# The mask of one key in a fused transformer block: from a small matrix product to an addition by VectorE

## The chip, the cores and the metric

The kernel runs on the 8 cores of one Trainium2 chip. Each core has its own engines: TensorE (PE in the profile, its weight loads PEld), VectorE (DVE), ScalarE (ACT), GpSimd (POOL) and SyncE (SP). The cores do not talk to each other; each computes 256 of the 2048 output rows. The metric is the device time in microseconds (us) of the slowest core.

## The reference

```
x = x + layernorm(attention_block(layernorm(x)))      # x: 4 x 512 x 128, float32
x = x + layernorm(ffn(layernorm(x)))

# attention_block, 16 heads of 64, S = 512 tokens:
q, k, v = LN_q(x) @ Wq + bq, LN_k(x) @ Wk + bk, LN_v(x) @ Wv + bv
scores  = q . k / sqrt(128)
mask    = triu(full((S, S), -999.0), k=S-1)           # one element: query 0, key S-1
p       = softmax(scores + mask)
h       = (p @ v) @ Wo + bo + x ;  out = gelu(LN(h) @ W1 + b1) @ W2 + b2 + h
# ffn: silu and gelu layers of width 512 with ternary weights
```

The mask has a single element that is not zero: query 0 may not see the last key. In this kernel a core has 256 of the 512 queries of one batch; the core that has query 0 has it on partition 0 of its first tile of 128 queries. For the other cores of the batch the mask value is zero, and they run the same instructions.

## The kernel before

The sixteen heads are worked off as eight pairs, j = 0 to 7. Per pair, the work is this:

- `keys(j)`, `queries(j)` (line 235): products that give the keys and queries of a pair. ScalarE rounds them (`kh`, `qh`), VectorE makes what the rounding left (`kl`, line 806; `ql`, line 811).
- `scores(j, t)` (line 300), for the two query tiles t = 0, 1: queries on the partitions, all 512 keys in a row, one PSUM bank for each head of the pair (banks `SC` and `SC + 1`). These scores are used for one thing only, the maximum of each row. Behind the scores of t = 0 stand two more products (line 303), with weights and columns from `mask_row`, which add the mask into the last two columns of each bank.
- `maxima(j, t)` (line 822): VectorE takes the negated maximum of each row of both banks. `scores(j, 1)` writes the same two banks, so it waits until `maxima(j, 0)` has read them (semaphore `max_made`), and `maxima(j, 0)` waits for the last product of `scores(j, 0)` (`sc_out`).
- `maxima_again(j)` (line 818, a small copy, a "CAST"), `turn_maxima(j)` (line 312, TensorE), `shift_rows(j)` (line 829, VectorE): the maxima are turned into a row and become `shift`.
- `shifted(j, g)` (lines 326 and 340): the scores again, transposed (keys on the partitions) and in split precision. Eight small products of `shifts(j)` (line 326) put the shift and the mask into the banks first; here the mask is part of `base` and `k_row`, and no part of the change.
- ScalarE: exp (line 626) and its rounding to half precision (`phi`, line 634). GpSimd: what the rounding left (`plo`, line 742). TensorE: `values` (lines 362 to 364); VectorE normalises (lines 834, 838); TensorE turns (line 392) and VectorE stores (line 844).
- `values_hi` (ACT, line 641) and `values_lo` (DVE, line 850) belong to the projection of v, eight tiles that are made in the prologue; `low_halves` (line 857) is a check of the later weights that VectorE fits in.

The order on every engine is written out by hand. In step i TensorE does

```
keys(i + 2); scores(i + 1, 0); shifted(i, 0); scores(i + 1, 1); shifted(i, 1); queries(i + 2)
values(i - 1, 0); turn_maxima(i + 1); turn_att(i - 2); values(i - 1, 1)
```

and VectorE does `maxima(i + 1, 0)`, `kl` of pair i + 2, `maxima(i + 1, 1)`, `maxima_again`, `low_halves`, `ql` of pair i + 2, `shift_rows(i + 1)`, then the output work of the pairs before. Every engine works its own list in order.

GpSimd fills `mask_row` at the start (lines 716, 728, 729), ahead of the splitting of weights and inputs (line 735).

Of the kernel before, what the change touches and what calls it, by code (L numbers as in the profile page):

```python
# [18 lines left out]
P = 128  # L19
CORES = 8  # L20
B, S, D = 4, 512, 128
# [3 lines left out]
H, HD = 16, 64  # L25
# [19 lines left out]
F32, F32R, F16 = mybir.dt.float32, mybir.dt.float32r, mybir.dt.float16  # L45
# [11 lines left out]
    _n += _count  # L57
VECTORS = tuple(VEC)

for _name in ("one_row", "last_key", "shift_base", "first_query", "mask_first", "mask_key"):  # L60
    VEC[_name] = (_n, 1)
    _n += 1
VCOLS = _n
# [9 lines left out]
A_B = range(2)  # L73
HALF = [slice(0, HD), slice(HD, P)]
# [5 lines left out]
SC = 4  # L80
# [10 lines left out]
def build(nc, a, out):  # L91
    with ExitStack() as stack:
        def tensor(name, shape, dt=F32):
            return stack.enter_context(nc.sbuf_tensor(name, shape, dt))

        def sem(name):
            return stack.enter_context(nc.semaphore(name))

        ps = stack.enter_context(nc.psum_tensor("ps", [P, 8, 512], F32))
# [14 lines left out]
        wfh = tensor("wfh", [P, FFN_GROUPS, 512], F32R)  # L114
        k_row = tensor("k_row", [P, S], F32R)
        base = tensor("base", [P, OWN_TOKENS])
        mask_row = tensor("mask_row", [P, P + 2], F32R)
        half = tensor("half", [P, 1])
        warm = tensor("warm", [P, 1])

# [15 lines left out]
        kh, kl = ([tensor(f"{n}{u}", [P, S], F32R) for u in range(SLOTS)] for n in ("kh", "kl"))  # L136
        qh, ql = ([tensor(f"{n}{u}", [P, OWN_TOKENS], F32R) for u in range(SLOTS)] for n in ("qh", "ql"))
# [28 lines left out]
                 "half_set ident_set constants_set neg_zeroed v_asked v_rooted z_made z_turned zk_made zq_made zkh_made zqh_made "  # L166
                 "zkl_made zql_made zv_made wkh_made wqh_made wkl_made wql_made ones_set bound_parts bound_out v_scales_set "
                 "v_out v_hi v_lo k_out q_out kh_made kl_made qh_made ql_made "
                 "sc_out max_twice max_made max_turned shift_made st_out exp_made phi_made phi_dve plo_pool plo_dve pv_out recip_made norm_made att_turned att_made "
                 "wfh_made xb_made steps h_out h_made hb2_made y_made y_turned yT_made m1_out m1_made m2_out lo_sized lo_turned lo_known a_made "  # L170
                 "x1_made z2_made z2_turned z2_hi z2_lo z2_joined gate_out up_out silu_made gated f_hi f_lo_pool f_lo_dve "
                 "g1_out g1_made g1_hi g1_lo_pool g1_lo_dve g2_out g2_made g2_hi g2_lo_pool g2_lo_dve o_out o_made res_made stored").split()
        s = {n: sem(n) for n in names}
        asked, rooted = ({k: sem(f"{n}_{k}") for k in NORMS} for n in ("asked", "rooted"))

        def col(name, n=0):
            at = VEC[name][0] + n
            return vec[:, at:at + 1]
# [4 lines left out]
        def tile(t):  # L183
            return slice(t * P, (t + 1) * P)
# [29 lines left out]
        with nc.Block() as block:  # L214
# [17 lines left out]
            def _(pe):  # L232
# [51 lines left out]
                def scores(j, t):  # L284

                    u = j % SLOTS
                    if t == 0:
                        pe.wait_ge(s["kh_made"], j + 1)
                        pe.wait_ge(s["qh_made"], j + 1)
                        if j == 0:  # L290
                            pe.wait_ge(s["constants_set"], 1)
                            pe.wait_ge(s["v_scales_set"], 1)
                        else:
                            pe.wait_ge(s["shift_made"], j)
                        if j >= 4:
                            pe.wait_ge(s["att_made"], j - 3)
                    else:
                        pe.wait_ge(s["max_made"], 2 * j + 1)
                    for h in A_B:
                        ins = pe.matmul(ps[:, SC + h, :], qh[u][HALF[h], tile(t)], kh[u][HALF[h], :], start=True, stop=t > 0)  # L300
                    if t == 0:
                        for h in A_B:
                            ins = pe.matmul(ps[:, SC + h, S - 2:S], mask_row[HALF[h], 0:P], mask_row[HALF[h], P:P + 2],  # L303
                                            start=False, stop=True)
                    ins.then_inc(s["sc_out"], 1)

                def turn_maxima(j):
# [118 lines left out]
                for bank in (ZT_DVE, ZT_ACT):  # L426
                    for t in range(KT):
                        if bank == ZT_DVE:
                            pe.wait_ge(s["z_made"], t + 1)
                        ins = pe.transpose(ps[:, bank, tile(t)], z[:, t, :], ident[:])  # L430
# [279 lines left out]
            @block.gpsimd  # L710
            def _(pool):
                pool.memset(half[:], -0.5).then_inc(s["half_set"], 1)
                for u in range(2):
                    pool.memset(neg[u][:].bitcast(F32), 0.0).then_inc(s["neg_zeroed"], 1)
                pool.memset(val[:, :, :, HD:V_LO].rearrange("p t h w -> p (t h) w"), 1.0).then_inc(s["ones_set"], 1)
                pool.memset(mask_row[:, 1:P + 1].bitcast(F32), 0.0)
                pool.wait_ge(s["given_in"], 16)
                pool.tensor_copy(ident_r[:], ident[:]).then_inc(s["ident_set"], 1)
                pool.wait_ge(s["half_set"], 1)
                pool.wait_ge(s["v_asked"], 2)  # L720
                pool.tensor_tensor(ry[:], rv[:], half[:].to_broadcast([P, KT + QT]), ALU.pow).then_inc(s["v_rooted"], 1)

                pool.wait_ge(s["z_made"], KT)
                pool.tensor_copy(k_row[:, 0:S - 1], col("one_row").to_broadcast([P, S - 1]))
                pool.tensor_copy(k_row[:, S - 1:S], col("last_key"))
                pool.tensor_copy(base[:, 1:OWN_TOKENS], col("shift_base").to_broadcast([P, OWN_TOKENS - 1]))
                pool.tensor_copy(base[:, 0:1], col("first_query"))
                pool.tensor_copy(mask_row[:, 0:1], col("mask_first"))
                pool.tensor_copy(mask_row[:, P + 1:P + 2], col("mask_key")).then_inc(s["constants_set"], 1)

                pool.wait_ge(s["zk_made"], 1)
                for w, hi, lo, hi_made, lo_made in ((wk, wkh, wkl, "wkh_made", "wkl_made"), (zk, zkh, zkl, "zkh_made", "zkl_made"),
                                                    (wq, wqh, wql, "wqh_made", "wql_made"), (zq, zqh, zql, "zqh_made", "zql_made")):
                    pool.wait_ge(s[hi_made], 1)
                    pool.tensor_tensor(lo[:], w[:], hi[:].bitcast(F32), ALU.subtract).then_inc(s[lo_made], 1)

                def probabilities_lo(j, g):
                    if j < LAST:
                        pool.wait_ge(s["phi_made"], 2 * j + g + 1)
                    else:  # L740
                        pool.wait_ge(s["phi_dve"], 1)
                    pool.tensor_tensor(plo[j % 2][:, g], p32[g][:], phi[j % 2][:, g], ALU.subtract).then_inc(s["plo_pool"], 1)  # L742

                for j in range(PAIRS):
                    probabilities_lo(j, 0)
                    if j < LAST - 1:
                        probabilities_lo(j, 1)

                def root(k):
                    pool.wait_ge(asked[k], 1)  # L750
                    pool.tensor_tensor(tr[k][:], trv[k][:], half[:].to_broadcast([P, QT]), ALU.pow).then_inc(rooted[k], 1)

                root("h")
                pool.wait_ge(s["y_made"], 1)
                pool.tensor_tensor(hb2[:], hid[:], row("b2").unsqueeze(1).to_broadcast([P, QT, D]), ALU.add)\
                    .then_inc(s["hb2_made"], 1)
                root("a")
                root("x")
                pool.wait_ge(s["z2_hi"], 1)
                pool.wait_ge(s["z2_lo"], 1)  # L760
                pool.tensor_tensor(z2T[:], z2h[:].bitcast(F32), z2l[:].bitcast(F32), ALU.add).then_inc(s["z2_joined"], 1)
                for name, src, hi, lo in (("f", f32, fh, fl), ("g1", g32["g1"], gh, gl), ("g2", g32["g2"], fh, fl)):
                    for o in POOL_LO[name]:
                        pool.wait_ge(s[f"{name}_hi"], o + 1)
                        pool.tensor_tensor(lo[:, o, :], src[:, o, :], hi[:, o, :].bitcast(F32), ALU.subtract)\
                            .then_inc(s[f"{name}_lo_pool"], 1)
                root("o")

            @block.vector
            def _(dve):  # L770
# [12 lines left out]
                for t in range(KT):  # L783
                    ins = dve.bn_stats(stat[:, t, :], x[:, t, :])
# [34 lines left out]

                def maxima(j, t):  # L820
                    dve.wait_ge(s["sc_out"], 2 * j + t + 1)
                    dve.tensor_reduce(neg[j % 2][:, t, :].rearrange("p (h w) -> p h w", h=2)[:, :, 0], ps[:, SC:SC + 2, :],  # L822
                                      AX, ALU.max, negate=True).then_inc(s["max_made"], 1)

# [177 lines left out]
def constants(core):  # L1002

    mask = MASK * ROOT if core % 2 == 0 else 0.0
    rounded = round(mask / 8) * 8
    own = {name: np.zeros(P, np.float32) for name in VEC if name not in VECTORS}
    for r in (0, HD):
        own["mask_first"][r] = mask
        own["mask_key"][r] = 1.0
    for r in range(0, P, 32):  # L1010
        own["one_row"][r] = 1.0
        own["last_key"][r:r + 3] = 1.0
        own["shift_base"][r] = P_SHIFT
        own["first_query"][r:r + 3] = P_SHIFT, rounded, mask - rounded
    return list(own.values())
# [44 lines left out]
```

## Time and profile before

| | |
|---|---|
| median of 3 runs | 113.07 us (113.02 to 113.2) |
| the profiled execution: its time | 113.02 us |
| its span on the slowest core (core 5) | 111.0 us |
| spans of the 8 cores | 109.4 to 111.0 us |
| granted TensorE clock, mean of a core | 0.979 to 0.993 |
| busy: PE, DVE, ACT, POOL | 83%, 73%, 61%, 45% of the span |

The span reaches from the first to the last instruction of a core; about 2.0 us of the time lie outside it. The profile is of core 5. Line numbers are those of the kernel before. Engine times are in microseconds from the start of the span.

### The profile page before, as it was taken

Reading aid. Unit: us, or ns where it says so; the run is one execution under the profiler, and the core shown is the slowest. Engines: PE = TensorE matmul, PEld = TensorE weight load, DVE = VectorE, ACT = ScalarE, POOL = GpSimd, SP = SyncE. Lnnn points to the kernel's source line nnn. Section 1 sums busy time; section 2 is a strip of 40 time slices with the busy share of each in tenths; the row PEclk is TensorE's granted clock in tenths of the full one; section 3 lists DMA queues with packets and bytes.
Section 4 is the critical chain, followed back from the end, with each engine's and each line's share of the span. In section 5 each row is a group of like instructions: output and inputs, shape, how many; then the busy total and the mean of one; then the engine's idle time right before and its main releaser. Section 6 shows DMA issues by size and latency. Waiting matters only on the chain.

```text
span 111.0 us, 2509 instructions; the slowest of 8 cores (109.4 to 111.0 us)
## 1 busy us (share of the span) xinstructions
PE 92.2 (83%) x1004; PEld 71.3 (64%) x1004; DVE 81.2 (73%) x174; ACT 67.6 (61%) x95; POOL 50.3 (45%) x48
## 2 busy tenths in 40 slices
PE   0098979799768799999999899988999979899920
PEld 0096533538447589697888878887848439789810
DVE  0067669799659989797979999798364753956962
ACT  4035865474996659697795959799006935852400
POOL 3045995000695545838386786270031222723520
PEclk9999999999999999999999999999999999999995
DMA  2999999940000000000000000000000000000001
GB/s 49 237 264 232 285 362 310 187 163 6 0 0 0 3 6 0 6 3 0 6 0 0 6 0 0 6 0 0 6 0 0 0 0 0 0 6 0 3 6 47
DMA packets 3180, 6.10 MB, mean 55 GB/s; under 512 B 352, under 2 KB 1120, under 8 KB 3168
## 3 DMA queue, kind: packets, MB, share of 16 engines
q1 hardware_dynamic: 2880, 5.77, 18.9%
q10 hardware_dynamic: 288, 0.16, 0.6%
q8 instruction: 9, 0.15, 0.6%
q14 instruction: 3, 0.02, 0.1%
HBM read 5.80 MB, written 0.13 MB: 53 GB/s over the span
## 4 chain that ended last, share of the span: by engine, by line
PE 52%; DVE 23%; ACT 7%; issue 6%; POOL 5%; DMA 4%; POOLq 1%; DVEq 0%; ACTq 0%
PE ps L340 9%; PE ps L235 5%; PE ps L416 5%; DMA given<-in_given 4%; DVE neg L822 4%; PE ps L300 4%; PE ps L281 3%; PE ps L326 3%; PE ps L362 3%; DVE val L850 3%; PE ps L363 2%; PE ps L364 2%; PE ps L509 2%; PE ps L515 2%; POOL plo L742 2%
## 5 line engine op out<-in xcount | busy, mean ns | idle before, releaser
L742 POOL TENSOR_TENSOR plo<-p,phi 128x1024 f16<-128x1024 f32 x14 | 30.0, 2140 | 25.9 <-ACT phi L634 23.8
L822 DVE TENSOR_REDUCE neg<-ps 128x2 fp32r<-128x1024 f32 x16 | 19.6, 1225 | 2.5 <-PE ps L303 2.3
L626 ACT ACTIVATE p<-ps 128x1024 f32<-128x1024 f32 x16 | 16.2, 1021 | 7.9 <-PE ps L340 7.9
L634 ACT ACTIVATE phi<-p 128x1024 f16<-128x1024 f32 x15 | 15.9, 1057 | 1.1
L362 PE MATMUL ps<-val,phi 128*128 128x65 f16 x112 | 11.7, 193 | 0.2 <-issue 0.2
L363 PE MATMUL ps<-val,phi 128*128 128x64 f16 x112 | 11.7, 194 | 0.0
L364 PE MATMUL ps<-val,plo 128*128 128x65 f16 x112 | 11.6, 192 | 0.0
L362 PEld LDWEIGHTS ps<-val,phi 128*128 128x128 f16 x112 | 10.3, 96 | 0.7 <-issue 0.3
L363 PEld LDWEIGHTS ps<-val,phi 128*128 128x128 f16 x112 | 10.3, 97 | 0.1
L364 PEld LDWEIGHTS ps<-val,plo 128*128 128x128 f16 x112 | 10.3, 99 | 0.0
L416 PE MATMUL ps<-given 128*128 128x128 f32 x31 | 5.4, 342 | 5.7 <-DMA given<-in_given 5.7
L340 PE MATMUL ps<-qh,kh 64*128 64x256 f32 x64 | 9.9, 305 | 0.0
L300 PE MATMUL ps<-kh,qh 64*128 64x512 f32 x32 | 7.9, 488 | 1.5 <-DVE neg L822 1.2
L340 PE MATMUL ps<-qh,kl 64*128 64x256 f32 x64 | 9.1, 279 | 0.0
L340 PE MATMUL ps<-ql,kh 64*128 64x256 f32 x64 | 9.1, 278 | 0.0
L281 PE MATMUL ps<-wv,zv 128*128 128x512 f32 x16 | 8.1, 609 | 0.8 <-DVE v_scales L869 0.8
L416 PEld LDWEIGHTS ps<-given 128*128 128x128 f32 x31 | 4.9, 183 | 5.7 <-DMA given<-in_given 5.7
L850 DVE SCALAR_TENSOR_TENSOR val<-ps,v_scales,val 128x512 f16<-128x512 f32 x8 | 5.9, 748 | 3.3 <-ACT val L641 3.1
L641 ACT ACTIVATE val<-ps,v_scales 128x512 f16<-128x512 f32 x8 | 5.5, 685 | 3.5 <-PE ps L281 3.2
L857 DVE TENSOR_REDUCE low_max<-wf 128x1 f32<-128x512 uint16 (+1 forms) x9 | 7.2, 797 | 0.0
L300 PEld LDWEIGHTS ps<-kh,qh 64*128 64x128 f32 x32 | 3.0, 183 | 6.4 <-issue 3.3
L420 PE MATMUL ps<-phi 128*128 128x512 f16 x31 | 7.0, 379 | 0.0
(170 smaller groups left out, 236.9 us busy)
## 6 DMA issues: line engine op xcount, KB each, us to landing
wf<-in_wf SPq DMA_DIRECT2D x11, 256.0 KB, 9.9
wqk<-in_wk SPq DMA_DIRECT2D x1, 512.0 KB, 6.2
wqk<-in_wq SPq DMA_DIRECT2D x1, 512.0 KB, 7.5
wv<-in_wv SPq DMA_DIRECT2D x1, 512.0 KB, 8.8
wo<-in_wo SPq DMA_DIRECT2D x1, 512.0 KB, 13.3
x<-in_x SPq DMA_DIRECT2D x1, 256.0 KB, 4.8
rows<-in_rows SPq DMA_DIRECT2D x1, 192.0 KB, 10.1
w1m<-in_w1m SPq DMA_DIRECT2D x1, 128.0 KB, 12.1
```

The lines of the kernel that those rows point to most:

```text
L281: pe.matmul(ps[:, value_bank(n), :], zv[:, tile(n // 2)], wv[:, n % 2 * 512:n % 2 * 512 + 512], start=True, stop=True).then_inc(s["v_out"], 1)
L300: ins = pe.matmul(ps[:, SC + h, :], qh[u][HALF[h], tile(t)], kh[u][HALF[h], :], start=True, stop=t > 0)
L340: ins = pe.matmul(ps[:, ST + 2 * g + h, t * OWN_TOKENS:(t + 1) * OWN_TOKENS], w[HALF[h], at], m[HALF[h], :], start=False, stop=(t, n) == ( ...
L362: pe.matmul(dst, ph, v[:, 0:V1], start=t == 0, stop=False)
L363: pe.matmul(dst[:, 0:HD], ph, v[:, V_LO:VW], start=False, stop=False)
L364: ins = pe.matmul(dst, pl, v[:, 0:V1], start=False, stop=t == KT - 1)
L416: pe.transpose(ps[:, WARM, 0:P], ident[:], ident[:])
L626: act.activation(p32[g][:].rearrange("p h t n -> p (h t n)"), ps[:, ST + 2 * g:ST + 2 * g + 2, :].rearrange("p b n -> p (b n)"), ACT.Exp, ...
L634: act.activation(phi[j % 2][:, g].rearrange("p h t n -> p (h t n)"), p32[g][:].rearrange("p h t n -> p (h t n)"), ACT.Copy).then_inc(s["ph ...
L742: pool.tensor_tensor(plo[j % 2][:, g], p32[g][:], phi[j % 2][:, g], ALU.subtract).then_inc(s["plo_pool"], 1)
L822: dve.tensor_reduce(neg[j % 2][:, t, :].rearrange("p (h w) -> p h w", h=2)[:, :, 0], ps[:, SC:SC + 2, :], AX, ALU.max, negate=True).then_i ...
L850: dve.scalar_tensor_tensor(at[:, :, V_LO:VW], ps[:, value_bank(n), :].rearrange("p (g w) -> p g w", w=HD), v_scales[:, 0:1], at[:, :, 0:HD ...
```

## The change

The two products of line 303 go, and with them the tile `mask_row`, its memset and its two copies on GpSimd, one column of constants, and the wait of `scores(0, 0)` for the constants. `scores(j, 0)` now ends with the second product of line 300. In their place VectorE, in `maxima(j, 0)`, first adds a column of the constants (the mask value on partition 0, zero elsewhere) to column 511 of both banks, 128 partitions by 2 elements read from PSUM and written back to PSUM, then waits for its own addition (semaphore `masked`), then takes the maximum as before. That is once per pair, eight times in all.

```
-                            pe.wait_ge(s["constants_set"], 1)
                             pe.wait_ge(s["v_scales_set"], 1)
...
                     for h in A_B:
-                        ins = pe.matmul(ps[:, SC + h, :], qh[u][HALF[h], tile(t)], kh[u][HALF[h], :], start=True, stop=t > 0)
-                    if t == 0:
-                        for h in A_B:
-                            ins = pe.matmul(ps[:, SC + h, S - 2:S], mask_row[HALF[h], 0:P], mask_row[HALF[h], P:P + 2],
-                                            start=False, stop=True)
+                        ins = pe.matmul(ps[:, SC + h, :], qh[u][HALF[h], tile(t)], kh[u][HALF[h], :], start=True, stop=True)
                     ins.then_inc(s["sc_out"], 1)
...
-                pool.memset(mask_row[:, 1:P + 1].bitcast(F32), 0.0)
...
-                pool.tensor_copy(base[:, 0:1], col("first_query"))
-                pool.tensor_copy(mask_row[:, 0:1], col("mask_first"))
-                pool.tensor_copy(mask_row[:, P + 1:P + 2], col("mask_key")).then_inc(s["constants_set"], 1)
+                pool.tensor_copy(base[:, 0:1], col("first_query")).then_inc(s["constants_set"], 1)
...
                 def maxima(j, t):
                     dve.wait_ge(s["sc_out"], 2 * j + t + 1)
+                    if t == 0:
+                        last = ps[:, SC:SC + 2, S - 1]
+                        dve.tensor_scalar(last, last, col("mask_first"), None, ALU.add).then_inc(s["masked"], 1)
+                        dve.wait_ge(s["masked"], j + 1)
                     dve.tensor_reduce(neg[j % 2][:, t, :].rearrange("p (h w) -> p h w", h=2)[:, :, 0], ps[:, SC:SC + 2, :],
                                       AX, ALU.max, negate=True).then_inc(s["max_made"], 1)
...
-    for r in (0, HD):
-        own["mask_first"][r] = mask
-        own["mask_key"][r] = 1.0
+    own["mask_first"][0] = mask
```

## Rows read from the trace of the kernel before

**Rows 1.** The page: the span, and busy time and share of each engine.
```profile
span 111.0 us, 2509 instructions; the slowest of 8 cores (109.4 to 111.0 us)
...
PE 92.2 (83%) x1004; PEld 71.3 (64%) x1004; DVE 81.2 (73%) x174; ACT 67.6 (61%) x95; POOL 50.3 (45%) x48
```

**Rows 2.** The chain that ended last, in order of time: start, length, what.
```profile
16.10 1.23 DVE neg L822
...
26.57 1.04 ACT p L626
...
32.41 1.13 DVE neg L822
...
35.40 1.43 DVE neg L818
```

**Rows 3.** Timeline of one step, 45 to 49.5 us: start, length, instruction, [idle before].
```profile
45.09 0.49 PE L300 MATMUL ps<-kh,qh 64*128 64x512 f32 x2
...
45.42 0.17 PE L303 MATMUL ps<-mask_row 64*128 64x2 f32 x2
...
45.52 0.51 PE L326 MATMUL ps<-shift,k_row 32*128 32x256 f32 x8
45.64 1.23 DVE L822 TENSOR_REDUCE neg<-ps 128x2 fp32r<-128x1024 f32 x1 [0.54 <-PE ps L303]
...
46.92 0.19 PEld L300 LDWEIGHTS ps<-kh,qh 64*128 64x128 f32 x2 [0.19 <-DVE neg L822]
46.92 0.50 PE L300 MATMUL ps<-kh,qh 64*128 64x512 f32 x2
...
47.26 0.29 PE L340 MATMUL ps<-qh,kh 64*128 64x256 f32 x2
...
48.73 0.17 DVE L818 CAST neg<-neg 128x4 fp32r<-128x4 f32 x1
...
49.23 2.14 POOL L742 TENSOR_TENSOR plo<-p,phi 128x1024 f16<-128x1024 f32 x1 [1.69 <-ACT phi L634]
...
49.27 0.42 PE L312 MATMUL ps<-ident_r,neg 128*128 128x128 f32 x2
```

**Rows 4.** Waits of line 300's weight loads: the sum, and three timeline rows.
```profile
PEld ps L300 <- DVE neg L822: 3.1, 7, 1.4
...
17.89 0.19 PEld L300 LDWEIGHTS ps<-kh,qh 64*128 64x128 f32 x2 [0.76 <-DVE neg L822]
...
33.60 0.19 PEld L300 LDWEIGHTS ps<-kh,qh 64*128 64x128 f32 x2 [1.37 <-DVE neg L822]
...
65.34 0.19 PEld L300 LDWEIGHTS ps<-kh,qh 64*128 64x128 f32 x2 [0.20 <-DVE neg L822]
```

**Rows 5.** Timeline of DVE: small operations that read PSUM, and what follows them.
```profile
14.09 0.15 DVE L868 TENSOR_SCALAR v_scales<-ps 128x1 f32<-128x1 f32 x1
14.27 0.16 DVE L869 RECIPROCAL v_scales<-v_scales 128x1 f32<-128x1 f32 x1
...
44.47 0.17 DVE L834 RECIPROCAL rz<-ps 128x4 f32<-128x4 f32 x1
44.67 0.42 DVE L838 TENSOR_TENSOR att<-ps,rz 128x256 f32<-128x256 f32 x1
```

**Rows 6.** Timeline around the second scores of pair 1, 26 to 29.5 us.
```profile
26.25 0.20 PEld L300 LDWEIGHTS ps<-kh,qh 64*128 64x128 f32 x2
26.36 0.40 PE L300 MATMUL ps<-kh,qh 64*128 64x512 f32 x2
...
26.80 1.23 DVE L822 TENSOR_REDUCE neg<-ps 128x2 fp32r<-128x1024 f32 x1
...
29.08 0.48 DVE L811 SCALAR_TENSOR_TENSOR ql<-ps,given,qh 128x256 fp32r<-128x256 f32 x1 [0.26 <-ACT qh L618]
```

**Rows 7.** Timeline of POOL: the prologue and pair 1.
```profile
13.96 1.27 POOL L735 TENSOR_TENSOR zkl<-zk,zkh 128x512 fp32r<-128x512 f32 x1 [0.33 <-ACT zkh L652]
...
34.67 2.13 POOL L742 TENSOR_TENSOR plo<-p,phi 128x1024 f16<-128x1024 f32 x1 [1.40 <-ACT phi L634]
```

More of the change, by code:

```diff
@@ L58 @@
 VECTORS = tuple(VEC)
-for _name in ("one_row", "last_key", "shift_base", "first_query", "mask_first", "mask_key"):
+for _name in ("one_row", "last_key", "shift_base", "first_query", "mask_first"):
     VEC[_name] = (_n, 1)
@@ L116, in build @@
         base = tensor("base", [P, OWN_TOKENS])
-        mask_row = tensor("mask_row", [P, P + 2], F32R)
         half = tensor("half", [P, 1])
@@ L168, in build @@
                  "v_out v_hi v_lo k_out q_out kh_made kl_made qh_made ql_made "
-                 "sc_out max_twice max_made max_turned shift_made st_out exp_made phi_made phi_dve plo_pool plo_dve pv_out recip_made norm_made att_turned att_made "
+                 "sc_out masked max_twice max_made max_turned shift_made st_out exp_made phi_made phi_dve plo_pool plo_dve pv_out recip_made norm_made att_turned att_made "
                  "wfh_made xb_made steps h_out h_made hb2_made y_made y_turned yT_made m1_out m1_made m2_out lo_sized lo_turned lo_known a_made "
```

## The prediction

> **What bounds the kernel now.** I read the page first. TensorE is busy for 83% of the span and VectorE for 73% [rows 1], which by itself would favour moving work from the first to the second. A share over the whole span doesn't answer the question, though: what counts is who waits for whom around line 300. So the second view is the chain that ended last [rows 2]. In the prologue it runs through line 822 (at 16.10 and again at 32.41 us); after that it names TensorE almost without a break. That last part needs care, because the chain goes to the instruction before on the same engine when the matmuls' modelled ends overlap. The third view is therefore the timeline of one step with all engines [rows 3]. There the reader is to see a handover: first scores on TensorE at 45.09, maximum on VectorE 45.64 to 46.87, second scores at 46.92. The weight loads of the second scores had stood idle for 0.19 us, and what ended that was line 822. The fourth view is the sum of such waits [rows 4]: 3.1 us in seven cases. Two are long (0.76 and 1.37 us), which leaves 3.1 - 0.76 - 1.37 = 0.97 us for five, 0.19 each: pairs 3 to 7, of which the rows show pair 4 and pair 7. So in the steady loop a stretch of every step, from the first scores to the second, is set by the first maximum, though TensorE looks full. The rest of the step is TensorE's.
>
> **What is removed on TensorE.** From the first score product to the next group it takes 45.52 - 45.09 = 0.43 us with the mask products and, at the second scores without them, 47.26 - 46.92 = 0.34 us [rows 3]. The two mask products thus cost TensorE 0.09 us per pair, not their busy 0.17. Over eight pairs this is 0.7 us, if TensorE could use it. But the work behind them, `shifted(i, 0)`, ends in a wait for the first maximum, so the 0.09 us only make that wait longer (0.19 becomes 0.28 before anything else moves).
>
> **What the scores' signal gains.** With the mask, VectorE starts at 45.64, which is 0.06 us after the score products' own modelled end of 45.09 + 0.49 = 45.58 [rows 3]. Without it, at pair 1's second scores, it starts at 26.80, 0.04 us after 26.36 + 0.40 = 26.76 [rows 6]. The mask products run in the shadow of the 512 columns; dropping them brings the signal forward by 0.01 to 0.02 us. I take 0.01.
>
> **What is added on VectorE.** An addition of 128x2 elements in PSUM, a wait for it, then the maximum. The trace has no VectorE operation that writes PSUM. The nearest that read it, with a dependent operation behind: line 868 (128x1) starts at 14.09, its follower at 14.27, so 0.18 us; line 834 (128x4) starts at 44.47, its follower at 44.67, so 0.20 us [rows 5]. These start-to-start times hold the operation and its wait. As a lower bound of the added time I take 0.17 (0.18 less the 0.01 above); as an upper bound 0.30, since the write to PSUM is unseen and even the 0.44 us between the start of a score product and the maximum that reads it [rows 6] holds 0.40 us of product, so that handing over PSUM data costs well under 0.1 us more than is already in the 0.20. I take c = 0.20 net per pair, near the 128x4 row.
>
> The same rows show that the semaphore is not the dear part: line 834 lasts 0.17 us and its follower starts 0.03 us later. The Trainium skill, VectorE: DVE Perf Modes, section "Rules for kernel authors", tells authors to minimise the count of VectorE operations and not the semaphores. By that rule the price is the added operation itself; its table of costs ("The TRN2 errata") gives 120 cycles plus the elements for a PSUM source, by my estimate 0.13 us here, where the trace's nearest rows have 0.15 and 0.17. With 0.13 the sum below would shrink by about a quarter of a microsecond.
>
> **Where c lies on the path, pair by pair.**
> Pair 0: VectorE goes from the maximum at 16.10 through its value work and the second maximum without idle time, and the chain goes with it [rows 2]. (That the second scores start only at 17.89 [rows 4] hides nothing, as VectorE itself is busy.) Cost c.
> Pair 1: the chain leaves VectorE for ScalarE's exp at 26.57 [rows 2]. The second scores' weight loads start at 26.25 and wait for nobody, and VectorE later idles 0.26 us before line 811 for ScalarE [rows 6]. Both give room for about one c; what would be late is `kl`, the second maximum and the small copy, and none of them is waited for before that idle. Cost 0; if the cover were gone, one c.
> Pair 2: the first maximum is on the chain (32.41), but the small copy of line 818 behind the second one lasts 1.43 us instead of 0.17 [rows 2], and it ends when GpSimd's `plo` does (34.67 + 2.13 = 36.80) [rows 7]. That copy could come 1.2 us later and end at the same time: c is absorbed. And GpSimd's operation starts from `shifted(1, 0)`, which comes 0.09 us earlier since the mask products ahead of it are gone. Gain 0.09.
> Pairs 3 to 7: the handover of rows 3. The second scores start c later, and all that TensorE has behind them (`shifted`, values, turning, the next keys) follows without another wait in the trace. Cost c each, 5 c.
> Sum: 6 c - 0.09 = 6 x 0.20 - 0.09 = 1.11 us. Bounds: 6 x 0.17 - 0.09 = 0.93 and 6 x 0.30 - 0.09 = 1.71; if one more pair hides it, 0.73.
>
> **What costs nothing.** VectorE's own load: it idles 0.54 us per step before the first maximum [rows 3], and the step gets longer by as much as is added. GpSimd's memset and two copies: its next work for pair 0 waits 0.33 us for ScalarE anyway [rows 7], so the prologue doesn't come forward. The dropped wait for the constants was not the last one of the first scores. No DMA moves.
>
> **The sum against the time.** The profiled execution took 113.02 us, with a span of 111.0 [rows 1] and 2.0 outside, which the change doesn't touch: span 112.1, time 114.1. The median of the runs shown is 113.07, and 113.07 + 1.11 = 114.18. I forecast 114.2 us, 1.0% slower.
>
> **Rivals.**
> (a) The addition is dearer than its neighbours because it writes PSUM: c between 0.30 and 0.40, time 114.8 to 115.4. For it: no row shows such a write. Against: no small operation in rows 5 is over 0.17 us. Chance 0.12.
> (b) The small copy is pushed into GpSimd's operation in the steady steps as in pair 2. Now it starts at 48.73 and GpSimd at 49.23 [rows 3]; afterwards the copy is c later and GpSimd 0.09 earlier, so the margin falls from 0.50 to about 0.21 us. It decides from c = 0.41 on. The copy would then end at about 49.14 + 2.14 = 51.28, and line 312 would start there instead of at 49.27 + c: 1.8 us per step hit. One step gives 116, all five over 120. Chance 0.04. The Trainium skill, SBUF — State Buffer, section "Who interferes with whom", calls the port pair that VectorE and GpSimd share an exclusive lock held for the whole instruction. By that rule the copy waits in full or not at all, which agrees with the 1.43 us of rows 2.
> (c) The other side: TensorE is the true bound, the 0.19 us wait of its weight loads is hidden under products still running, and the addition fits into what VectorE has free. Then the kernel gains 0.09 x 8 = 0.7 us, 112.4 us. It decides where the second scores are no longer released by line 822, that is if c were below zero. For it: 83% busy, the chain's names, the modelled ends that overlap at 46.92. Against: 46.87 to 46.92 in every steady step is the same handover, and the five equal waits. Chance 0.06.
> (d) The cost is hidden in most pairs as in 1 and 2, and the 0.09 us returns in the prologue: two c less two gains, within 0.2% (0.23 us, about what a measurement of this kernel tells from no change). Chance 0.08.
> The forecast itself (0.73 to 1.71, times 113.8 to 114.8) has 0.70.
>
> **Range and chances.** Below 113.7 lie (c) and (d), 0.14; above 115.1 lie (b) and a third of (a), 0.08. The range 113.7 to 115.0 leaves out about 0.2. Faster 0.06, same 0.08, slower 0.86.
>
> **What would show it.** Right: an added VectorE operation of 0.15 to 0.2 us ahead of each first maximum; the period of a steady step up by 0.2 us; line 300's second weight loads idle for about 0.45 us (0.19 + 0.09 + c less rounding) behind line 822; line 326 about 0.09 us nearer to the first scores; pair 2's small copy ending with GpSimd as before. Wrong: a period that doesn't grow, a copy of over 1 us in the steady steps, or an addition of 0.3 us or more.

## The result

The change makes the kernel slower: 114.67 us (median of 12 runs, 114.12 to 115.04) against 113.04 us for the kernel before, a ratio of 1.0138 with a 95% interval of 1.0111 to 1.0164, so 1.25 to 1.85 us. The forecast was 114.2 us, slower, in a range of 113.7 to 115.0.

The page of the changed kernel is of core 7 and has line numbers of its own (the added operation is line 815, the maxima 817, the small copy 809, the scores 298, the shift products 320, the shifted scores 334). It answers to [rows 1]:

```profile
span 112.3 us, 2481 instructions; the slowest of 8 cores (110.5 to 112.3 us)
...
PE 94.4 (84%) x988; PEld 72.6 (65%) x988; DVE 83.0 (74%) x182; ACT 67.9 (60%) x95; POOL 49.9 (44%) x45
```

Sixteen instructions fewer on TensorE, and it is busy 2.2 us longer. Cores 1 and 3 of the same kernel are busy for 93.0 and 92.9 us, 1.4 to 1.5 less than this one: a first sign that this core's clock differs. The chain, which answers to [rows 2], now names what it glossed over before:

```profile
15.39 0.24 DVE ps L815
15.65 1.23 DVE neg L817
...
26.12 1.04 ACT p L620
...
46.13 0.24 DVE ps L815
46.39 1.24 DVE neg L817
47.63 0.04 issue
47.67 0.50 PE ps L298 x2
```

In the steady step it leaves TensorE for the addition and the first maximum. Nothing of this is a new dependency; the matmuls' modelled ends no longer cover the gap. The timeline of the same step, as [rows 3]:

```profile
45.59 0.49 PE L298 MATMUL ps<-kh,qh 64*128 64x512 f32 x2
...
46.02 0.30 PEld L320 LDWEIGHTS ps<-shift,k_row 32*128 32x128 f32 x8 [0.24 <-issue]
46.02 0.51 PE L320 MATMUL ps<-shift,k_row 32*128 32x256 f32 x8
46.13 0.23 DVE L815 TENSOR_SCALAR ps<-ps,given 128x2 f32<-128x2 f32 x1 [0.56 <-PE ps L298]
...
46.39 1.23 DVE L817 TENSOR_REDUCE neg<-ps 128x2 fp32r<-128x1024 f32 x1
...
47.67 0.19 PEld L298 LDWEIGHTS ps<-kh,qh 64*128 64x128 f32 x2 [0.44 <-DVE neg L817]
47.67 0.50 PE L298 MATMUL ps<-kh,qh 64*128 64x512 f32 x2 [0.23 <-DVE neg L817]
...
49.48 0.17 DVE L809 CAST neg<-neg 128x4 fp32r<-128x4 f32 x1
...
49.73 2.14 POOL L733 TENSOR_TENSOR plo<-p,phi 128x1024 f16<-128x1024 f32 x1 [1.96 <-ACT phi L628]
```

Count from the first scores: the addition starts 46.13 - 45.59 = 0.54 us later (0.55 to the maximum before), the maximum 0.80, the second scores 2.08 instead of 46.92 - 45.09 = 1.83. So an addition costs 0.25 us. The small copy now stands 0.25 us ahead of GpSimd instead of 0.50. And the shift products start 46.02 - 45.59 = 0.43 us after the first scores, exactly as with the mask products between them.

**Two things that a span hides.** The spans differ by 112.3 - 111.0 = 1.3 us, but the two profiles don't begin alike: VectorE's reciprocal of the scales of v, behind the inputs, starts at 14.27 in the core shown before [rows 5] and, in cores 7 and 3 of the changed kernel, at:

```profile
13.56 0.16 DVE L864 RECIPROCAL v_scales<-v_scales 128x1 f32<-128x1 f32 x1
```
```profile
14.18 0.17 DVE L864 RECIPROCAL v_scales<-v_scales 128x1 f32<-128x1 f32 x1
```

Counted from there to the end of the span, the eight cores of the kernel before all take 96.7 us. The changed kernel's fall into two groups: four take 98.0 to 98.2 (core 3: 112.2 - 14.18 = 98.0), the other four 98.8 to 98.9 (core 7: 112.3 - 13.56, within the rounding). I call this figure the core's run. What separates the groups is in the busy times of 33 to 37 us, core 7 and then core 5 (columns: stretch, length, busy time and instructions of each engine, granted clock):

```profile
33.00:37.00 4.00, 3.58 (x34) 3.18 (x35) 3.71 (x6) 1.63 (x4) 2.13 (x1) 0.57 0.00 0
```
```profile
33.00:37.00 4.00, 2.94 (x48) 2.60 (x49) 3.96 (x5) 2.86 (x5) 2.13 (x1) 1.00 0.00 0
```

Core 7 has a granted clock of 0.57 on average here, mostly the lower level (1.2 GHz), core 5 the higher (2.4 GHz). It fell after TensorE had stood still for the first maximum of pair 2, which lasts longer now:

```profile
33.41 0.80 PE L298 MATMUL ps<-kh,qh 64*128 64x512 f32 x2 [1.44 <-DVE neg L817]
```

Before, that wait of the products was 1.17 us, and none of the eight profiled cores showed the dip. So the change has two effects: 1.3 to 1.5 us on every core, and a further 0.7 us or so on those that lose clock.

### The profile page after: what moved, and what is told of

Same layout as the page of the kernel before. It is cut to its first block, busy times and chain, and to the rows that moved or that the text cites. A ratio compares the mean times of both kernels' runs of the same rounds, so it can differ in the third digit from the quotient of the medians.

```text
span 112.3 us, 2481 instructions; the slowest of 8 cores (110.5 to 112.3 us)
## 1 busy us (share of the span) xinstructions
PE 94.4 (84%) x988; PEld 72.6 (65%) x988; DVE 83.0 (74%) x182; ACT 67.9 (60%) x95; POOL 49.9 (44%) x45
## 4 chain that ended last, share of the span: by engine, by line
PE 52%; DVE 27%; issue 6%; ACT 5%; POOL 4%; DMA 3%; POOLq 1%; DVEq 0%; ACTq 0%
DVE neg L817 9%; PE ps L334 7%; PE ps L234 6%; PE ps L410 5%; PE ps L298 5%; PE ps L280 3%; PE ps L356 3%; PE ps L357 3%; DMA given<-in_given 3%; PE ps L358 3%; DVE val L845 3%; PE ps L503 2%; PE ps L509 2%; PE ps L386 2%; POOL plo L733 2%
## 5 line engine op out<-in xcount | busy, mean ns | idle before, releaser
L410 PE MATMUL ps<-given 128*128 128x128 f32 x31 | 6.0, 365 | 4.3 <-DMA given<-in_given 4.3
L334 PEld LDWEIGHTS ps<-qh,kh 64*128 64x128 f32 x64 | 6.3, 194 | 1.1
```

Source lines behind the costliest of these rows:

```text
L334: ins = pe.matmul(ps[:, ST + 2 * g + h, t * OWN_TOKENS:(t + 1) * OWN_TOKENS], w[HALF[h], at], m[HALF[h], :], start=False, stop=(t, n) == ( ...
L410: pe.transpose(ps[:, WARM, 0:P], ident[:], ident[:])
```

## The experiments

Ten kernels, in the order in which they ran. "Run" is the figure defined above, for cores that stay at full clock.

**1. The addition alone.** Mask products kept, a column of zeros (`no_mask`, declared elsewhere) added by VectorE besides.

```
...
+                    if t == 0:
+                        last = ps[:, SC:SC + 2, S - 1]
+                        dve.tensor_scalar(last, last, col("no_mask"), None, ALU.add).then_inc(s["masked"], 1)
+                        dve.wait_ge(s["masked"], j + 1)
```

> The kernel before with its two mask products kept, and VectorE's addition put in besides; it adds a column of zeros, so nothing is left out. My theory (the addition lies on the handover from the first maximum to the second scores, the products cost nothing there): it is as slow as the changed kernel, 1.011 to 1.016 of before, steady step 6.27 + 0.26 = 6.53 us. Rival (the products on TensorE matter): 0.7 us slower than the changed kernel, 1.020.

Ratio 1.0167 (1.0117 to 1.0217), run 98.1 to 98.3 us; one of the eight cores lost clock. The addition alone is the whole loss. The products bring back at most 0.1 us of run when they go.

**2. The removal alone.** The changed kernel without the addition and its wait, so that the row maxima leave out the mask.

> The changed kernel without the addition and its wait: the mask is left out of the row maxima (it stays in the shifted scores). My theory: the 0.09 us that TensorE saves per pair ends in its wait for the first maximum, so the time is that of before within 0.2% (0 to -0.15 us), steady step 6.27 us, the weight loads' wait 0.28 us instead of 0.19. Rival (TensorE is the bound): 0.7 us faster, 0.994.

Ratio 0.9987 (0.9954 to 1.0021), run 96.6 us against 96.7 on seven cores; the eighth lost clock and took 97.1, although its wait in pair 2 was no longer than before (1.18 us). TensorE as the bound is refuted. But the expected longer wait of the weight loads is refuted too, and that is the more instructive miss. Weight loads of one step, core 5:

```profile
44.81 0.19 PEld L298 LDWEIGHTS ps<-kh,qh 64*128 64x128 f32 x2 [0.36 <-issue]
45.25 0.30 PEld L320 LDWEIGHTS ps<-shift,k_row 32*128 32x128 f32 x8 [0.24 <-issue]
...
46.64 0.19 PEld L298 LDWEIGHTS ps<-kh,qh 64*128 64x128 f32 x2 [0.18 <-DVE neg L813]
```

The wait is 0.18 us, not 0.28, and line 320 again starts 0.43 to 0.44 us after the scores: its weight loads stand idle for 0.24 us until the 512 columns have nearly run through. The mask products had filled a gap that is there without them; what makes the gap is taken up below. They saved TensorE nothing by going.

**3. Two additions.** A second one, of zeros, behind the first.

```
...
                         dve.tensor_scalar(last, last, col("mask_first"), None, ALU.add).then_inc(s["masked"], 1)
-                        dve.wait_ge(s["masked"], j + 1)
+                        dve.wait_ge(s["masked"], 2 * j + 1)
+                        dve.tensor_scalar(last, last, col("no_mask"), None, ALU.add).then_inc(s["masked"], 1)
+                        dve.wait_ge(s["masked"], 2 * j + 2)
```

> The changed kernel with a second addition (of zeros) behind the first, each with its wait. My theory: another 0.26 us in each of the pairs 3 to 7 and in pair 0, steady step 6.79 us, 1.3 us more on a core whose clock stays at full rate, 1.025 of before; more if more cores show the clock at half around pair 2. The small copy of the maxima comes about 0.26 us later and is still ahead of GpSimd in the steady steps only if the margin (0.25 us in the changed kernel: 49.48 against 49.73) holds; if not, copies of over 1 us and a jump of 2 us or more per step.

Ratio 1.1055 (1.1013 to 1.1097), 124.94 us: the jump, not the 1.3 us. The small copy takes 2.1 us in two to four of the five last pairs, differently from core to core. Of the cores at full clock, core 3 has two such copies and a run of 103.3 us, core 0 has four and 106.7, so 1.7 us for each. On core 3, a step in which it comes in time and one in which it doesn't:

```profile
41.55 2.18 POOL L733 TENSOR_TENSOR plo<-p,phi 128x1024 f16<-128x1024 f32 x1 [2.35 <-ACT phi L628]
...
41.55 0.17 DVE L809 CAST neg<-neg 128x4 fp32r<-128x4 f32 x1
...
48.30 2.12 POOL L733 TENSOR_TENSOR plo<-p,phi 128x1024 f16<-128x1024 f32 x1 [2.01 <-ACT phi L628]
...
48.32 2.14 DVE L809 CAST neg<-neg 128x4 fp32r<-128x4 f32 x1
```

Started together, the copy is done in 0.17 us; started 0.02 us after GpSimd's, it ends with it. My margin was 0.25 us and a second addition costs 0.26. The Trainium skill (SBUF — State Buffer, "Who interferes with whom") speaks of an exclusive lock for the whole instruction, and the trace agrees: the copy never ran at half speed, but in full or not at all.

**4. Filling the wait.** The changed kernel, with four products on TensorE ahead of the second scores of pair 2.

```
                     shifted(i, 0)
+                    if i == 1:
+                        pe.wait_ge(s["v_lo"], 2 * KT)
+                        pe.wait_ge(s["phi_made"], 2)
+                        for _ in range(4):
+                            pe.matmul(ps[:, PV, :], phi[0][:, 0, 0, 0, 0:P], phi[0][:, 0, 0, :, :].rearrange("p t n -> p (t n)"),
+                                      start=True, stop=True)
                     scores(i + 1, 1)
```

> The changed kernel with four 128x512 half-precision products on TensorE in step 1, between the transposed scores and the second scores of pair 2, where TensorE waits over 1.2 us for the first maximum; their result is not used. Theory (the half clock on four of eight cores is brought on by that wait, and costs 0.8 us there): no core with a mean clock of 0.97 or less, spans of all cores 98.0 us after the scale's reciprocal as in the undisturbed ones, 0.2 to 0.4 us faster than the changed kernel (1.010 to 1.012 of before). Rival (the clock falls whatever TensorE does there): cores at 0.968 as before, time as the changed kernel.

All eight cores stay at full clock with a run of 98.0 to 98.1 us; of the 1.44 us for which TensorE's products stood idle, 0.35 us are left. Over six runs, 0 of 48 cores had a mean clock under 0.976; for the changed kernel it was 25 of 96, for the kernel before 11 of 136. The idle time in that wait does bring on the dip, though a core needn't fall: three of four do not. How much its length matters is less sure, as experiment 2, with the wait of the kernel before, had the dip on 11 of 80 cores. Ratio 1.0131 (1.0097 to 1.0165): what this is worth in the time of the slowest core isn't resolved against 1.0138.

**5. Four forms of the operation** in one kernel, products kept.

> The kernel before with its products kept and one 128x2 operation ahead of each first maximum, in four forms by pair: read PSUM and write PSUM with a column of zeros from the constants (pairs 0 and 4), the same into SBUF (1 and 5), with the number 0.0 in place of the column into PSUM (2 and 6), the same into SBUF (3 and 7). It tells what makes the addition 0.23 us and not 0.17. Theory (the write to PSUM is dear): 0.23 us for the even pairs, 0.17 for the odd ones. Rival (reading the column of constants is dear): 0.23 for pairs 0, 1, 4, 5 and 0.17 for 2, 3, 6, 7.

Only two runs, so its time isn't read. Groups of VectorE's operations, mean ns in the last figure before the bar:

```profile
L829 DVE TENSOR_SCALAR ps<-ps,given 128x2 f32<-128x2 f32 x2 | 0.5, 228 | 0.7 <-PE ps L304 0.6
...
L829 DVE TENSOR_SCALAR side<-ps,given 128x2 f32<-128x2 f32 x2 | 0.4, 215 | 0.6 <-PE ps L304 0.6
...
L827 DVE TENSOR_SCALAR ps<-ps 128x2 f32<-128x2 f32 x2 | 0.3, 164 | 0.6 <-PE ps L304 0.6
...
L827 DVE TENSOR_SCALAR side<-ps 128x2 f32<-128x2 f32 x2 | 0.3, 160 | 0.6 <-PE ps L304 0.6
```

Writing PSUM instead of SBUF costs 4 to 13 ns. Taking the scalar from a column of the constants instead of from the instruction costs 55 to 64 ns. (Each form ran in pairs of its own, and in the changed kernel the same addition differs by up to 10 ns from pair to pair, so the first figure is hardly more than that.) The rival holds, my theory falls.

**6. The kernel before, its small copy rewritten.**

```
-                    dve.tensor_copy(quarters[:, :, :, 1, 0], quarters[:, :, :, 0, 0]).then_inc(s["max_twice"], 1)
+                    dve.tensor_reduce(quarters[:, :, :, 1, 0], quarters[:, :, :, 0, 0:1].bitcast(F32), AX, ALU.max).then_inc(s["max_twice"], 1)
```

> The kernel before with line 818's copy of the maxima written as a maximum over one element, so that it is no copy of the kind that waited 1.25 us in pair 2; same result. Theory (that copy waits for GpSimd's operation, which absorbed the addition in pair 2): it takes 0.17 to 0.2 us in every pair, line 312 of pair 2 starts 0.77 us earlier, and the time falls by 0.7 to 0.8 us, 0.993 to 0.994 of before. Rival (the copy waits for something else, or the time is lost again to the next wait): 1.4 us in pair 2 as before, or no gain.

Run 95.7 us on all eight cores, 1.0 us less than before; ratio 0.9888 (0.98 to 0.9977). That is more than the 0.7 to 0.8 us expected; where the rest comes from is open. In pair 2 the operation runs in the midst of GpSimd's (from 34.61 us, 2.14 long):

```profile
35.35 0.17 DVE L818 TENSOR_REDUCE neg<-neg 128x4 fp32r<-128x4 f32 x1
```

**7. The changed kernel, its small copy rewritten.**

> The changed kernel with the same rewritten copy. Theory: pair 2 no longer absorbs the addition, so the difference to e6_before_reduce is one addition more than between the two kernels of the study, 1.55 to 1.6 us instead of 1.3 on cores at full clock; against before 0.8 us slower, 1.007. Rival (pair 2 absorbs it in another way): the difference stays at 1.3 us, 1.005.

Run 97.3 us, so 1.6 us more than experiment 6, against the 1.3 to 1.4 between the two kernels of the study; ratio 1.0121 (1.0039 to 1.0202), too wide to use, and one core lost clock. Without the lock, pair 2 pays for its addition. That shows that the lock had absorbed it.

**8. Two additions with the rewritten copy.**

> The kernel with two additions and the rewritten copy. Theory (the 12 us of the two-additions kernel are copies that lose to GpSimd by some hundredths of a microsecond): no small copy over 0.25 us, steady step 6.79 us, 1.5 us slower than e7_after_reduce, 1.020 to 1.022 of before. Rival (a second addition is dear for another reason): it stays at over 1.08.

No operation of line 809 over 0.25 us, and a run of 99.1 to 99.3 us where experiment 3 has 103 to 107 on its cores at full clock. The 1.8 us over experiment 7 are seven additions of 0.26, one more than I had counted: at this length pair 6 pays too. Ratio 1.0351 (1.0229 to 1.0473), above the 1.020 to 1.022 expected. Three of the eight cores lost clock and took 100.6 to 100.7 us, which would bring the slowest core up to about 1.035; I take it for the reason, without a test.

**9. Rewritten copy and filling products**, mask as before.

> The kernel before with the rewritten copy and the four filling products of step 1 on TensorE; nothing of the mask is changed. Theory: every core ends 95.7 us after the scale's reciprocal as in e6_before_reduce and none shows a mean clock of 0.97 or less, time 1.0 us under before, 0.990 to 0.993. Rival (the filling products push the second scores of pair 2 back): ends at 95.9 or later.

Ratio 0.9898 (0.9846 to 0.995), 111.89 us, run 95.7 to 95.9 us, no core of 48 lost clock. This and experiment 6 beat both kernels of the study, by 1% against the kernel before, and both intervals leave out 1.

**10. The addition as a sum of two tensors**, in the changed kernel.

```
-                        dve.tensor_scalar(last, last, col("mask_first"), None, ALU.add).then_inc(s["masked"], 1)
+                        dve.tensor_tensor(last, last, col("mask_first").to_broadcast([P, 2]), ALU.add).then_inc(s["masked"], 1)
```

> The changed kernel with the addition written as a sum of two tensors (the column spread over the two elements) instead of a sum with a column as the operation's scalar. Theory (it is the fetch of the column as a scalar that makes 0.23 us out of 0.16): 0.16 to 0.18 us for the addition, 0.06 us less in each of six pairs, ends 0.35 us earlier than the changed kernel's 98.0 after the reciprocal, 1.010 to 1.012 of before. Rival (any read of the column costs it): 0.23 us, no difference.

The same column, the same values:

```profile
L815 DVE TENSOR_TENSOR ps<-ps,given 128x2 f32<-128x2 f32 x8 | 1.3, 166 | 2.3 <-PE ps L298 2.3
```

against 225 ns in the changed kernel. Run 97.6 to 97.8 us, 0.3 to 0.4 less. Two cores lost clock, and the ratio of 1.0142 (1.0095 to 1.0188) shows no gain.

## Why the prediction was right, and where its steps were not

The bound was read rightly: the handover from first maximum to second scores, in spite of 83% on TensorE and a chain that named little else. Experiments 1 and 2 show that the addition alone makes the loss and the removal brings nothing. Pair by pair, on core 1 at full clock in both kernels (run 110.7 - 14.05 = 96.65 and 111.3 - 13.29 = 98.01 us). A pair's figure is the delay, counted from the reciprocal, with which the operations on the pair behind it begin, less the delay before; the forecast had c = 0.20:

| pair | forecast | measured |
|---|---|---|
| 0 | 0.20 | 0.25 |
| 1 | 0 | 0 |
| 2 | -0.09 | 0 |
| 3, 4, 5 | 0.20 each | 0.25 to 0.26 each |
| 6 | 0.20 | 0.09 |
| 7 | 0.20 | 0.24 |
| sum | 1.11 | 1.36 |

**The price of the addition was mis-sized**, 0.20 for a measured 0.25. The step that failed is the choice of the nearest row: [rows 5] has operations whose scalar stands in the instruction (line 868) or that have none (line 834), and the added one takes its scalar from a column. That was in the diff. Experiments 5 and 10 put 0.06 us on it. Six times 0.05 makes 0.30 us. Rival (a) foresaw a dearer addition, but for a reason that experiment 5 refutes: the write to PSUM is nearly free.

**"The two mask products thus cost TensorE 0.09 us per pair" was wrong.** It was the difference of two gaps, 0.43 and 0.34 us, with different followers: the shift products take 32 rows of the array, the second scores are followed by products on 64. With the mask products gone the gap is still 0.43 (experiment 2). Hence no gain in pair 2 (0.09 us). The weight loads of the changed kernel show the two cases in one step:

```profile
46.46 0.19 PEld L334 LDWEIGHTS ps<-qh,kh 64*128 64x128 f32 x2
...
47.78 0.19 PEld L334 LDWEIGHTS ps<-qh,kh 64*128 64x128 f32 x2
```

Behind the second scores (47.67), line 334's loads start after 0.11 us. Behind the shift products, where the same line follows products on 32 rows, they start 0.07 us before those products' modelled end (46.02 + 0.51), as line 320's do behind the scores (46.02 against 45.59 + 0.49). The Trainium skill (TensorE: Matmul & The Clock Gate, "Part 3: Packing small matmuls — row/col tiling") says that weight loads overlap with running products only where the rows of the array differ. The trace agrees for line 320, whose loads idle 0.24 us; it doesn't for line 334, whose loads start 0.11 us after those of line 298 on the same rows. That the change in the number of rows makes the gap is read from these traces and wasn't tested: line 320 also stands behind waits for four semaphores in the program, and the second scores' follower behind none. The shift products' own follower has no wait either and still shows the late loads, which speaks for the rows.

**Pair 6 was taken as a steady step and is not.** Its step has no keys to make, so the first scores of pair 7 wait for VectorE (line 844), and there VectorE had an idle moment too short for the profile to print:

```profile
61.35 0.68 DVE L857 TENSOR_REDUCE low_max<-wf 128x1 f32<-128x512 uint16 x1
61.61 0.46 ACT L618 ACTIVATE qh<-ps,given 128x256 fp32r<-128x256 f32 x1
62.10 0.48 DVE L811 SCALAR_TENSOR_TENSOR ql<-ps,given,qh 128x256 fp32r<-128x256 f32 x1
```

Line 811 needs `qh`, which ScalarE has ready at 61.61 + 0.46 = 62.07. VectorE's two operations lie 0.75 us apart from start to start in the kernel before and 0.60 in the changed one, where `qh` is there in time. The difference of 0.15 us is about what the pair doesn't pay (0.25 - 0.09 = 0.16); that this idle moment is the cause is read from the trace and wasn't tested by itself.

The sum closes: 1.11 + 0.30 + 0.09 - 0.16 = 1.34, measured 1.36. The two errors that made it too small are larger than the one that made it too large. One sign that the prediction named came true by luck: the second weight loads were to idle for about 0.45 us (0.19 + 0.09 + c less rounding) and idle for 0.44, but that is 0.19 + 0.25, with no 0.09 in it. Line 326 did not come nearer to the first scores, and the addition took 0.22 to 0.23 us and not 0.15 to 0.2.

**The clock had no step at all.** The difference of the medians is 1.6 us, some 0.25 us more than the cores at full clock lose. That rest lies within the interval; more cores at half clock for some 3 us (25 of 96 against 11 of 136) are the likely source, but experiment 4, which removes the dips, didn't resolve it in the time. That the range up to 115.0 held the median all the same is in part luck. The wait of 1.37 us in [rows 4] was in my hands as a term that would grow by c, and I didn't ask what the clock does in it.

**The collision of rival (b)** was placed rightly, and priced at 1.8 us a step against the 1.7 of experiment 3. It would decide from c = 0.41 on, I wrote; with the 0.09 struck out the margin is 0.50, and two additions at 0.51 to 0.52 us meet it within 0.02 us. The change used up half of that margin.

## What to carry to other kernels

Price an added operation by a row of the same form, with its scalar from the same place, and before crediting a removed product look at what its follower's weight load waits for: a product in a gap costs nothing. Find the handover in the timeline of one step, not in busy shares, and then list for every neighbour how far it stands from an operation that it may collide with; a small delay is cheap until it crosses that distance. Compare kernels from a common event behind the inputs and on cores with the same granted clock, or a span will mix three effects.

## What the runs showed of the hardware

- A 128x2 operation of VectorE on PSUM takes 0.16 us with its scalar in the instruction, 0.22 to 0.23 with a column as the scalar, and 0.17 as a sum of two tensors that reads the same column. Writing to PSUM or SBUF makes at most 13 ns.
- A copy of 128x4 elements took 0.8 to 2.15 us where it came up behind a running operation of GpSimd, while a maximum over one element, with the same input and output, ran through it in 0.17 us (experiments 3 and 6).
- After a wait of TensorE of 1.17 us between products, 11 of 136 cores of the kernel before and 11 of 80 of experiment 2 had half clock for some 3 us; after one of about 1.4 us, 25 of 96 of the changed kernel, 10 of 40 of experiment 1 and 14 of 48 of experiment 10. With four products put into the wait it was none of 96 (experiments 4 and 9).
